# Last feed-forward of a decoder: Strassen's scheme two levels deep instead of one, on tiles of 1,024 tokens

## What was changed

Tiles are now of 1,024 tokens, four of them, and each of the seven outer products of a square layer is itself made by seven inner products of quarter-size matrices. An outer product is a "block" of 7 inner products; two layers of one tile have 14 blocks. An inner product is two row blocks of 128 rows by 256 tokens, each accumulated over two matmuls, both in one PSUM bank. VectorE makes the outer differences (`turn`, 2,048 elements for each partition), the inner differences of the next block (`inner_turn`, four operations of 512 elements), the inner sums, and the outer sums, for which an already written quadrant serves as base. ScalarE copies the first inner product of each block out of PSUM and applies GELU to whole quadrants. In the first tile GpSimd makes the 14 x 7 inner weight blocks out of the raw weights and the SP queue stores them in memory (DRAM); in the later tiles they are read back, two blocks of buffers in turn. The loop over tiles is now written out instead of being a hardware loop, and the second hidden tile lies in the memory of x. The diff, cut to its core:

```diff
...
-    HC, HW, HO = CI // 2, W // 2, INNER // 2
...
+    TT, HC, HO, QW = 2 * W, CI // 2, INNER // 2, W // 2
+    TILES, ORDER = T // TT, (1, 6, 7, 5, 3, 2, 4)
+    LAYERS, BLOCKS = 2 * TILES, 14 * TILES
...
+    raw = [st.sb(f"w_outer{k}", [P, HC, HO]) for k in range(4)]
+    kept_blocks = nc.dram_tensor("ffn1_blocks", (14, P, 7 * W), F32, kind="Internal").ap()
...
+    xt = st.sb("x_tile", [P, 4, C, W])
+    hidden = [st.sb("hidden_a", [P, CI, TT]), xf[:].rearrange("p c (a k) -> p (c a) k", k=TT)]
+    turned = {n: st.sb(n, [P, HC, W]) for n in ("t1", "t2", "t4")}
+    inner_x = [{n: st.sb(f"{n}_{u}", [P, 2, QW]) for n in ("tau1", "tau2", "tau3", "tau4")} for u in range(2)]
+    wb = [st.sb(f"w_inner{u}", [P, 7, 2, QW]) for u in range(2)]
+    p1_kept = st.sb("p1_kept", [P, 2, 2, QW])
+    silu = p1_kept[:].rearrange("p k m n -> p k (m n)")
+    a2, a3, a4 = (st.sb(n, [P, 2, QW]) for n in ("u2", "u3", "u4"))
     ps = [st.ps(f"bank{k}") for k in range(8)]
-    def place(k, l, m):
-        return 28 * l + 7 * m + (1, 6, 7, 5, 3, 2, 4).index(k)
-    def r(k, l, m):
-        return ps[place(k, l, m) % 8][:, 0:HW]
-    with nc.Block() as block:
-        @block.sync
+    W_AT = {1: 0, 2: 1, 4: 2, 5: 3, 6: 4, 7: 5, 3: 6}
...
+    def quarters(a):
+        return {11: a[:, 0:2, 0:QW], 12: a[:, 0:2, QW:W], 21: a[:, 2:4, 0:QW], 22: a[:, 2:4, QW:W]}
+    def halves(h):
+        return {11: h[:, 0:HC, 0:W], 12: h[:, 0:HC, W:TT], 21: h[:, HC:CI, 0:W], 22: h[:, HC:CI, W:TT]}
+    def outer_x(l, k):
+        h = halves(hidden[l])
+        return {1: h[11], 6: turned["t2"][:], 7: h[12], 5: turned["t1"][:], 3: h[22], 2: h[21], 4: turned["t4"][:]}[k]
+    def bank(g, k):
+        return ps[(7 * g + ORDER.index(k)) % 8][:].rearrange("p (m n) -> p m n", m=2)
+    def block(t, l, k):
+        return 14 * t + 7 * l + ORDER.index(k)
...
+            for l in range(2):
+                a, b, c, d = roles[l]
+                for i in range(7):
+                    g = 7 * l + i
+                    sp.wait_ge(filled, ONE + g + 1)
+                    sp.dma_start(kept_blocks[g], wb[g % 2][:].rearrange("p j c n -> p (j c n)")).then_inc(kept[g % 2], 16)
+                    if i == 2:
+                        sp.dma_start(raw[b][:], part(l, "w12")).then_inc(raw_here[b], 16)
+                    if i == 4:
+                        sp.dma_start(raw[a][:], part(l, "w22")).then_inc(raw_here[a], 16)
+                    if l == 0 and i >= 3:
+                        k = i - 3
+                        sp.dma_start(raw[roles[1][k]][:], part(1, ("w11", "w21", "w22", "w12")[k])).then_inc(raw_here[roles[1][k]], 16)
+            for t in range(TILES):
+                for g in range(max(14 * t + 2, 14), min(14 * t + 16, BLOCKS)):
+                    sp.wait_ge(p_done, ONE + 7 * (g - 1))
+                    for u in range(2):
+                        sp.wait_ge(kept[u], ONE + 16 * 7)
+                    sp.dma_start(wb[g % 2][:].rearrange("p j c n -> p (j c n)"), kept_blocks[g % 14]).then_inc(back[g % 2], 16)
...
-                def product(k, m, w, x, wait=None):
-                    for c in range(HC):
-                        if wait is not None and m == 0:
-                            wait(c)
-                        mm = pe.matmul(r(k, l, m), w[:, c, m * P:(m + 1) * P], x[:, c, :], start=c == 0, stop=c == HC - 1)
-                    mm.then_inc(p_done, 1)
...
-                for m in range(HC):
-                    p1(m)
-                    if first and m == 0:
-                        pe.wait_ge(s_done[l], ONE + 4)
-                    p6(m)
-                    p7(m)
-                    p5(m)
-                    p3(m)
-                    p2(m)
-                    p4(m)
...
+            def bank_read(q):
+                g, at = q // 7, q % 7
+                if at == 0:
+                    pe.wait_ge(e_done, ONE + g + 1)
+                elif at < 3:
+                    pe.wait_ge(sum_done, ONE + 3 * g + at)
...
+                    pe.wait_ge(y_done, ONE + 4 * g + at - 2)
...
+                if l == 0:
+                    pe.wait_ge(gated, ONE + 2 * CI * (t + 1))
+                    pe.wait_ge(x_added, ONE + 2 * C * t)
+                for k in ORDER:
+                    g = block(t, l, k)
+                    x, tau, w = quarters(outer_x(l, k)), inner_x[g % 2], wb[g % 2]
+                    if t == 0:
+                        pe.wait_ge(filled, ONE + g + 1)
+                    else:
+                        pe.wait_ge(back[g % 2], ONE + 16 * (g // 2 - 6))
+                    pe.wait_ge(tau_done, ONE + 4 * g + 4)
+                    moving = {1: x[11], 6: tau["tau2"][:], 7: tau["tau3"][:], 5: tau["tau1"][:], 3: x[22], 2: x[21], 4: tau["tau4"][:]}
+                    for at, j in enumerate(ORDER):
+                        if 7 * g + at >= 8:
+                            bank_read(7 * g + at - 8)
+                        for m in range(2):
+                            for c in range(2):
+                                mm = pe.matmul(bank(g, j)[:, m, :], w[:, W_AT[j], c, m * P:(m + 1) * P], moving[j][:, c, :], start=c == 0, stop=c == 1)
+                        mm.then_inc(p_done, 1)
...
+                pe.wait_ge(y_done, ONE + 4 * 14 * (t + 1))
+                for u in (1, 0):
+                    if u == 1:
+                        pe.wait_ge(gelu_done, ONE + 32 * t + 16 + 8)
+                    else:
+                        pe.wait_ge(gelu_done, ONE + 32 * t + 32)
+                    for m in range(C):
+                        for c in range(CI):
+                            mm = pe.matmul(ps[2 * u + m][:], w3[:, c, m * P:(m + 1) * P], hidden[0][:, c, u * W:(u + 1) * W],
+                                           start=c == 0, stop=c == CI - 1)
+                        mm.then_inc(out_done, 1)
...
+                for l in range(2):
+                    for i, k in enumerate(ORDER):
+                        g = block(t, l, k)
+                        act.wait_ge(p_done, ONE + 7 * g + 1)
+                        act.wait_ge(y_done, ONE + 4 * max(g - 1, 0))
+                        act.copy(p1_kept[:, g % 2], bank(g, 1)).then_inc(e_done, 1)
+                        if i >= 4:
+                            gelu(t, l, ORDER[i - 1])
+                        if i == 0 and l == 1:
+                            gelu(t, 0, 4)
+                gelu(t, 1, 4)
...
+                def fill(k, src, l=l):
+                    g = block(0, l, k)
+                    w = wb[g % 2]
+                    s = {11: src[:, 0:2, 0:QW], 12: src[:, 2:4, 0:QW], 21: src[:, 0:2, QW:W], 22: src[:, 2:4, QW:W]}
+                    if g >= 2:
+                        pool.wait_ge(p_done, ONE + 7 * (g - 1))
+                        pool.wait_ge(kept[g % 2], ONE + 16 * (g // 2))
+                    pool.tensor_tensor(w[:, 3], s[21], s[22], ALU.add).then_inc(inner_done, 1)
+                    pool.tensor_tensor(w[:, 5], s[11], s[21], ALU.subtract).then_inc(inner_done, 1)
+                    pool.wait_ge(inner_done, ONE + 6 * g + 1)
+                    pool.tensor_tensor(w[:, 4], w[:, 3], s[11], ALU.subtract).then_inc(inner_done, 1)
+                    pool.tensor_copy(w[:, 0], s[11]).then_inc(inner_done, 1)
+                    pool.tensor_copy(w[:, 1], s[12]).then_inc(inner_done, 1)
+                    pool.tensor_copy(w[:, 2], s[22]).then_inc(inner_done, 1)
+                    pool.wait_ge(inner_done, ONE + 6 * g + 3)
+                    pool.tensor_tensor(w[:, 6], s[12], w[:, 4], ALU.subtract).then_inc(filled, 1)
+                pool.wait_ge(ra, ONE + 16 * na)
+                fill(1, a)
+                pool.wait_ge(rb, ONE + 16 * nb)
+                pool.wait_ge(rc, ONE + 16 * nc_)
+                pool.tensor_tensor(c, b, c, ALU.add).then_inc(outer_done, 1)
+                pool.wait_ge(outer_done, ONE + 4 * l + 1)
+                pool.tensor_tensor(b, a, b, ALU.subtract).then_inc(outer_done, 1)
+                pool.wait_ge(outer_done, ONE + 4 * l + 2)
+                pool.wait_ge(filled, ONE + 7 * l + 1)
+                pool.tensor_tensor(a, c, a, ALU.subtract).then_inc(outer_done, 1)
+                pool.wait_ge(outer_done, ONE + 4 * l + 3)
+                fill(6, a)
+                fill(7, b)
+                fill(5, c)
+                pool.wait_ge(rd, ONE + 16 * nd)
+                pool.tensor_tensor(d, d, a, ALU.subtract).then_inc(outer_done, 1)
+                pool.wait_ge(outer_done, ONE + 4 * l + 4)
+                fill(3, d)
+                pool.wait_ge(rb, ONE + 16 * (nb + 1))
+                fill(2, b)
+                pool.wait_ge(ra, ONE + 16 * (na + 1))
+                fill(4, a)
...
+            def turn(t, l, n):
+                h, layer = halves(hidden[l]), 2 * t + l
+                t1, t2, t4 = (turned[k][:] for k in ("t1", "t2", "t4"))
+                if n > 1:
+                    dve.wait_ge(t_done, ONE + 4 * layer + n - 1)
+                if n == 1:
```

(263 more changed lines are left out.)

131 lines of the change are left out of this document (11 added, 120 removed).

## What the kernel has to compute

```python
def _tlin(x, w, s):
    return jnp.einsum('bsi,oi->bso', x, w) * s
h = jax.nn.silu(_tlin(x, w1_w, w1_s)) * _tlin(x, w2_w, w2_s)
h = jax.nn.gelu(_tlin(h, h1_w, h1_s), approximate=False)
h = jax.nn.gelu(_tlin(h, h2_w, h2_s), approximate=False)
return _tlin(h, w3_w, w3_s)
...
x = _layernorm(x + _L1_ffn_ref(x, ...), axis=-1)
```

## The kernel as it stood

| | us |
|---|---|
| median of 3 runs | 4756.27 |
| lowest, highest | 4756.09, 4760.13 |
| the profiled execution: its own time | 4754.84 |
| the profiled execution: its span | 4753.0 |

### Its profile

The page is one execution under the profiler, slowest core; times in us unless marked ns, Lnnn a source line. Parts: engine busy times, 40 slices in busy tenths (PEclk is TensorE's granted clock), DMA queues, the critical chain, the costliest instruction groups (busy, mean ns, idle before and its releaser), DMA issues. The chain is left out here.

```text
span 4753.0 us, 64240 instructions
## 1 busy us (share of the span) xinstructions
PE 3844.5 (81%) x19294; PEld 2535.6 (53%) x19310; DVE 3196.3 (67%) x7347; ACT 2036.9 (43%) x4483; POOL 501.5 (11%) x695
## 2 busy tenths in 40 slices
PE   6566666666666637778989999899998999999999
PEld 3344444454454434344655555434445777777776
DVE  4999999999999993876767777634445333333333
ACT  5344444444444412775655556565653111111112
POOL 1111111111111111211000001101110000000000
PEclk7566666666666657999999999899999999999999
DMA  0000000000000001000000000000003000000001
GB/s 21 7 8 9 7 10 7 8 7 8 10 7 8 7 7 44 28 22 10 1 2 1 1 1 1 23 0 0 0 0 133 9 9 10 1 10 9 9 5 67
DMA packets 53045, 62.69 MB, mean 13 GB/s; under 512 B 6319, under 2 KB 34657, under 8 KB 52016
## 3 DMA queue, kind: packets, MB, share of 16 engines
q1 hardware_dynamic: 50672, 58.53, 3.7%
q0 software_dynamic: 1024, 0.28, 0.2%
q10 hardware_dynamic: 1088, 0.84, 0.1%
HBM read 42.83 MB, written 16.25 MB: 12 GB/s over the span
## 5 line engine op out<-in xcount | busy, mean ns | idle before, releaser
L2707 DVE TENSOR_TENSOR mesa_far_products<-mesa_far_products 128x128 f32<-128x128 f32 (+22 forms) x656 | 399.6, 609 | 3.3
L2699 DVE TENSOR_TENSOR mesa_far_products<-mesa_U 128x1760 f32<-128x1760 f32 (+3 forms) x224 | 401.5, 1793 | 0.0
L1840 DVE TENSOR_REDUCE nsa_top<-nsa_scores 128x4 f32<-128x256 f32 (+2 forms) x384 | 181.6, 528 | 111.4 <-PE nsa_scores L1521 93.2
L2148 PE MATMUL mesa_bank<-mesa_identity,mesa_k_beta 128*128 128x128 f32 x64 | 21.2, 434 | 281.4 <-ACT mesa_solution L2298 281.4
L2190 PE MATMUL mesa_bank<-mesa_v,mesa_weights 128*128 128x16 f32 x1024 | 186.6, 325 | 73.9 <-DVE mesa_weights L2636 55.6
L2190 PEld LDWEIGHTS mesa_bank<-mesa_v,mesa_weights 128*128 128x128 f32 x1024 | 184.7, 274 | 110.5 <-DVE mesa_weights L2636 84.0
L2139 PE MATMUL mesa_bank<-mesa_kk,all_x 128*128 128x136 f32 x1024 | 206.0, 362 | 42.1 <-issue 34.2
L2350 ACT ACTIVATE all_x<-mesa_bank 128x512 f32<-128x512 f32 x128 | 76.0, 597 | 364.0 <-DVE mesa_weights L2636 338.2
L2123 PE MATMUL mesa_bank<-mesa_log_f_upto,mesa_after 128*128 128x512 f32 x256 | 225.6, 979 | 6.1 <-ACT all_x L2350 5.2
L2139 PEld LDWEIGHTS mesa_bank<-mesa_kk,all_x 128*128 128x128 f32 x1024 | 186.8, 261 | 61.8 <-issue 59.5
L509 ACT ACTIVATE ffn_hidden_b<-ffn_hidden_b,ffn_row_scales 128x256 f32<-128x256 f32 x128 | 65.0, 507 | 327.4 <-DVE ffn_hidden_b L567 327.4
(11 more groups left out here) (493 smaller groups left out, 9669.7 us busy)
## 6 DMA issues: line engine op xcount, KB each, us to landing
x_out<-all_x SPq DMA_DIRECT2D x16, 512.0 KB, 6.5
all_x<-x_out SPq DMA_DIRECT2D x15, 512.0 KB, 7.8
mesa_x_chunk<-in_x SPq DMA_DIRECT2D x32, 128.0 KB, 2.5
mesa_x_residual<-in_x SPq DMA_DIRECT2D x32, 128.0 KB, 2.5
x_out<-mesa_wo_out SPq DMA_DIRECT2D x32, 128.0 KB, 2.2
x_out<-ffn_x_tile SPq DMA_DIRECT2D x7, 512.0 KB, 3.1
ffn_h_w<-in_h1T SPq DMA_DIRECT2D x3, 1024.0 KB, 11.4
ffn_h_w<-in_h2T SPq DMA_DIRECT2D x3, 1024.0 KB, 15.3
```

Of the source, the lines that this page charges most:

```text
L1840: dve.tensor_reduce(mx[:, u, r, :], S_[:, :, cols], AX.X, ALU.max).then_inc(s["max_done"], 1)
L2699: a = step(dve.tensor_tensor(far_p[:, 0:rows * size, :].rearrange("p (i j) s -> p i j s", i=rows), U[:, 0:rows, r:DH + 1, :], U[:, r, 0:ro ...
L2707: a = step(dve.tensor_tensor(far_p[:, 0:half * size, :], far_p[:, 0:half * size, :], far_p[:, (left - half) * size:left * size, :], ALU.add))
```

## Timing with the edit

The kernel now needs 2.5% more time.

The changed kernel takes 4877.22 us (median of 4 runs, 4876.4 to 4878.21) against 4758.2 us beside it: a ratio of 1.0249, 95% interval 1.0235 to 1.0263. It is slower by 119 us, a little more than twice the 54 to 56 us that were forecast, and lies above the stated range.

A forecast was written before the change was run, and what follows sets the result against it. TensorE was taken to bound the last feed-forward, so only its work or new waits count. Waits exceeding the 97 us saving by 55 us over four tiles, plus 5 us for the first tile, gave 4812 us, range 4765 to 4865.

The forecast's parts named there:

- the stated range: Whole kernel: predicted time 4812 us, with a range of 4765 to 4865 us.
- the sign: Whole kernel: slower was given a chance of 0.80, same 0.06, faster 0.14.
- this mechanism: Square layers: TensorE starts no block before its four inner differences, which VectorE makes only after the fifth product's sum.
- TensorE's saving: Square layers: 98 products instead of 112 at 1.73 us, 24.2 us less per tile, about 97 us over four.
- The waits: TensorE ahead of blocks: 1.2 to nearly 5 us each, 38 us per tile with ends of gates and layers.
- The clock: TensorE's matmuls: a product was priced at 1.73 us throughout, with no term for a lower clock behind waits.
- The first tile: GpSimd fills a block's weights in about 7 us, inside a block's time; 5 us were added for this tile.
- The sum: Last feed-forward: waits 14 us above the saving per tile, 55 us over four, plus 5 us for the first.
- The way to the other side: VectorE's operations overlap at their ends and run nearly back to back: waits 15 us per tile, about 4725 us.

## Review

### Why the sign was right and the size was wrong

The main cause of the measured slowdown is where VectorE makes the operands of the next block. It made the inner differences (and up to two outer ones) only behind the sum of the fifth of seven products, and TensorE could start no block without them. With that work moved ahead of the first quadrant's sums, and nothing else changed, the kernel took 4753.0 us instead of 4877.2 us, at the same busy time of VectorE in the second tile (168.4 and 168.8 us). The forecast had this mechanism and the sign right. What failed were two terms of its sum: it priced the slower clock behind the waits at nothing, where about 44 us came of it, and GpSimd's work in the first tile at 5 us, where it cost 34 to 37 us. Point by point:

- **TensorE's saving: right.** The forecast was 24.2 us less matmul time per tile of 1,024 tokens, by 14 products fewer at 1.73 us. A product still takes 1.73 us. A tile was 275.8 us before; in the changed kernel's second tile the gates and the output take 82.5 us and the 98 products 169.3 us, together 251.8 us, 24.0 less.
- **The waits: right in place, a little large.** The forecast was 1.2 us ahead of a plain block, 2.4 us behind late sums, 3.5 us with one outer difference, nearly 5 us with two; the trace has 0.83, 2.03, 3.22 and 4.70 us idle, and about 0.2 us more each from start to start. Per tile 38 us were forecast; the second tile has 30.3 us idle, 33.6 us from start to start. This part alone, 9.6 us per tile beyond the saving, makes the kernel 38 us slower. The forecast had 55 us here; by luck the 17 us too many hid part of what it left out elsewhere.
- **The clock: missed.** The forecast's sum took every matmul at the full clock, without a reason why waits should leave it there. The granted clock of the second tile is 0.96 (1.00 is 2.4 GHz, the other level 1.2 GHz), and a product's eight records take up to 3.75 us instead of 1.97 us behind waits of 2 us and more; behind the longest wait the granted clock of such a product was 0.50. What is left of that tile beyond 251.8 us of work and 33.6 us of waits is 11.1 us (the products behind the waits, summed up, come to 11.0 us more than at full clock), so about 44 us over four tiles. With the outer differences cut to 16 columns in three tiles the second tile was 24.1 us shorter, of which only 15 us were waits, and its clock 0.99. The page "TensorE: Matmul & The Clock Gate" of the Trainium skill, section "HAM oscillation — how this bites in real kernels", tells of a kernel in which waits for DMAs between groups of matmuls let the array fall back to the half clock, so that the next group starts slow; the trace agrees, with other waits, 3.5 against 1.97 us. Not each wait did it: behind one of 3.23 us the matmuls ran at full speed.
- **The first tile: the step that was most undersized.** The forecast gave GpSimd 7 us for a block's weights, less than a block's 12.1 us, and added 5 us. From the third block on they took 8 to 10 us, and GpSimd was in time all the same: in the changed kernel's trace it ended each block's weights 8 us or more ahead of TensorE's start of that block. But where GpSimd read SBUF, VectorE's 512-element sums with both sources in SBUF took up to 1.74 us (3.12 and 4.28 us beside its sums of 2,048 elements) instead of 0.69 us, and these stand in the chain that TensorE waits for. The first tile took 333.7 us, 37 us more than the second: TensorE stood idle 29 us longer, and for 8 us more it was busy at a lower clock (0.91 against 0.96). With GpSimd's sums left out from the third block on the first tile took 298.7 us, and the kernel 4827.7 us. The page "SBUF — State Buffer" of the Trainium skill, section "Who interferes with whom", says that a VectorE instruction with two SBUF inputs contends with a GpSimd instruction that reads SBUF, and that one with at most one SBUF input, outside VectorE's modes with two ports, does not; the trace agrees with both, the sum with a PSUM source beside it kept its 0.69 us.
- **The sum.** 38 us of waits beyond the saving, 44 us of slow clock and 34 to 37 us of contention make 116 to 119 us; the stage grew by 117.2 us. The forecast had 55 us for the first, nothing for the second and 5 us for the last. Its own terms add up to 4816 us, not to its 4812 us, and it took its window of 136.00 us for a tile of 512 tokens, which takes 137.89 us; neither bears on the miss.
- **The way to the other side.** The forecast named back-to-back operations of VectorE as what would bring about 4725 us. They did start 0.60 to 0.72 us apart, yet the waits stayed at 33.6 us per tile and not 15, since the chain behind the fifth product was too long. What brings the time down is their place: 4753.0 us with the order moved, and 4707.6 us with GpSimd's sums left out besides (that kernel's weights are not the right ones, so it shows a bound and not a result). The first of these is 0.1% below the kernel before, so the second level as it stands gains next to nothing even with the order moved: its first tile still takes 315.3 us against 261.5 us of the second.

### What to carry to other kernels

When a change takes work from the engine that sets the time, write down for every unit of that work what must be ready ahead of it, and how far ahead of its start the other engine's queue gets to it; an in-order queue with slack on average still stalls the reader when the next unit's operands stand behind the last sums of this one. Price the longer waits of TensorE with the slow matmuls behind them too; here, with waits of 2.0 to 4.7 us among them, these came to about a third on top of all waits. Before giving sums to GpSimd because it is idle, look whether VectorE reads both sources from SBUF at that time.

### What the runs showed of the hardware beyond what was expected

- GpSimd and VectorE slow each other: VectorE's 512-element sum from SBUF 0.69 to 1.74 us, GpSimd's 1.27 to 1.71 us, its copies of 512 elements 0.61 to 1.07 us. Beside a GpSimd sum of 2,048 elements (4.5 to 5.0 us) one VectorE sum took 4.28 us, and with the order moved two took 4.97 us each.
- The same wait does not always lower the clock: behind waits of 3.22 and 3.23 us in one tile the first eight records took 3.51, 1.97, 2.81 and 2.69 us; behind 0.83 us none took longer than 1.97 us. With the order moved the one wait of 2.90 us in each of the three later tiles was followed by 1.97, 3.64 and 3.46 us. What decides it is not shown.
